# A megakernel's tail: where TensorE does the row sums of the first 32 tokens

**Trace summary.** One profiled execution on the slowest core, in us unless ns is written; L12 is line 12 of the kernel. 1 busy time (PEld: TensorE's weight loads), 2 busy tenths in 40 slices (PEclk: granted clock), 3 DMA queues, 4 the chain that ended last, 5 costly groups with the idle time before them and its releaser, 6 DMA issues.

```text
span 157.3 us, 3569 instructions; the slowest of 8 cores (153.7 to 157.3 us)
## 1 busy us (share of the span) xinstructions
PE 142.6 (91%) x995; PEld 126.9 (81%) x995; DVE 95.9 (61%) x226; ACT 77.0 (49%) x217; POOL 62.9 (40%) x89
## 2 busy tenths in 40 slices
PE   5889999988699999999999999889998979898882
PEld 5778999977598899999999998879796958757560
DVE  1274666717945834946844735937967667968571
ACT  3133088678363863354254564658502478950110
POOL 5056064660500030000020549998365799960000
PEclk9978999999999999999999999999999999999999
DMA  2999999920000000000000025000000016000000
GB/s 71 210 302 289 303 337 239 183 61 4 4 0 0 4 2 0 4 4 0 0 4 0 0 71 202 0 2 2 4 0 0 4 61 209 0 0 0 4 4 17
DMA packets 6289, 10.23 MB, mean 65 GB/s; under 512 B 925, under 2 KB 3902, under 8 KB 6142
## 3 DMA queue, kind: packets, MB, share of 16 engines
q1 hardware_dynamic: 6270, 10.00, 22.9%
HBM read 9.92 MB, written 0.08 MB: 64 GB/s over the span
## 4 chain that ended last, share of the span: by engine, by line
PE 45%; SPq 14%; issue 10%; DVE 8%; POOL 7%; DMA 7%; ACT 6%; POOLq 1%; DVEq 0%; ACTq 0%
PE bank L1329 9%; DMA bo_r<-bo 7%; PE bank L1310 6%; PE bank L1331 4%; PE bank L1380 4%; PE bank L1481 3%; ACT decay L756 3%; POOL decay L417 3%; SPq L509 2%; SPq L493 2%; PE bank L1289 2%; POOL rows L423 2%; PE bank L1292 2%; PE bank L1299 2%; PE bank L1295 2%
## 5 line engine op out<-in xcount | busy, mean ns | idle before, releaser
L1329 PE MATMUL bank<-rows,ptH 128*128 128x386 f32 (+1 forms) x104 | 34.0, 377 | 0.0
L727 ACT ACTIVATE ptH<-bank 128x384 fp32r<-128x384 f32 (+1 forms) x32 | 16.4, 519 | 20.5 <-PE bank L1310 20.3
L1331 PE MATMUL bank<-rows,ptL 128*128 128x194 f32 (+1 forms) x104 | 26.3, 253 | 0.0
L975 DVE TENSOR_TENSOR ptL<-bank,ptH 128x384 fp32r<-128x384 f32 (+1 forms) x32 | 18.7, 586 | 11.6 <-ACT ptH L727 11.6
L964 DVE TENSOR_REDUCE cmax<-bank 128x1 f32<-128x384 f32 (+2 forms) x32 | 18.0, 567 | 11.6 <-PE bank L1299 11.5
L1081 DVE TENSOR_TENSOR_SCAN state<-decay,bank 128x512 f32<-128x512 f32 x16 | 18.8, 1212 | 4.5 <-PE bank L1459 1.9
L1331 PEld LDWEIGHTS bank<-rows,ptL 128*128 128x128 f32 (+1 forms) x104 | 19.9, 191 | 0.0
L1329 PEld LDWEIGHTS bank<-rows,ptH 128*128 128x128 f32 (+1 forms) x104 | 19.6, 189 | 0.2
L719 ACT ACTIVATE prob<-bank,nmax 128x384 f32<-128x384 f32 (+2 forms) x32 | 17.3, 595 | 0.5 <-DVE nmax L968 0.5
L1481 PE MATMUL bank<-decay,ident 128*128 128x256 f32 x62 | 16.3, 392 | 1.0 <-DVE decay L1086 0.5
L1310 PE MATMUL bank<-ident,prob 128*128 128x128 f32 (+1 forms) x104 | 16.6, 276 | 0.3 <-DVE ptL L975 0.3
(11 more groups left out here) (253 smaller groups left out, 282.1 us busy)
## 6 DMA issues: line engine op xcount, KB each, us to landing
decay<-wq SPq DMA_DIRECT2D x4, 256.0 KB, 7.2
decay<-wk SPq DMA_DIRECT2D x4, 256.0 KB, 7.9
wo_s<-wo SPq DMA_DIRECT2D x1, 1024.0 KB, 13.4
bcr<-bc_scratch SPq DMA_DIRECT2D x2, 512.0 KB, 4.6
ct<-bc_scratch SPq DMA_DIRECT2D x2, 512.0 KB, 4.3
state<-ctxT SPq DMA_DIRECT2D x4, 192.0 KB, 5.8
bcr<-ctx SPq DMA_DIRECT2D x2, 288.0 KB, 9.1
state<-ctxT SPq DMA_DIRECT2D x2, 256.0 KB, 5.2
```

The source lines that it names most:

```text
L727: act.activation(ptH[i % PT_BUFS][:, 0:n, :], pt_of(t, g)[:, 0:n * P].rearrange("p (n q) -> p n q", n=n), ACT.Copy).then_inc(s_ptH, 1)
L975: dve.tensor_tensor(ptL[i % PT_BUFS][:, 0:n, :], pt_of(t, g)[:, 0:n * P].rearrange("p (n q) -> p n q", n=n), ptH[i % PT_BUFS][:, 0:n, :].b ...
L1329: pe.matmul(o_of(t)[:, 0:RW], ptH[i % PT_BUFS][0:m, k, :], rows[0:m, k0 + k, :], start=k0 + k == 0, stop=False)
L1331: last = pe.matmul(o_of(t)[:, 0:RH], ptL[i % PT_BUFS][0:m, k, :], rows[0:m, k0 + k, 0:RH], start=False, stop=k0 + k == KT - 1)
```

**Old kernel.**

- time, median of 3 runs: 159.12 us (158.15 to 162.21)
- the profiled execution's own time: 158.85 us
- span of its slowest core (core 5): 157.3 us (others 153.7 to 156.6)
- TensorE matmul / weight load busy: 142.6 us (91%) / 126.9 us (81%)
- VectorE / ScalarE / GpSimd busy: 95.9 us (61%) / 77.0 us (49%) / 62.9 us (40%)
- granted TensorE clock, last 60 us: 0.9 or more of full speed in every slice
- row sums (L1481), matmul busy: 16.3 us, 62 records of 392 ns

**Task.**

```python
x = x + xattn(layernorm(x), ctx)   # 64 tokens, 1601 keys, 16 heads of 64; output projection Wo
x = x + mamba(layernorm(x), ...)   # per token: dt, B, C from x; then the scan below; out_proj
x = x + ffn(layernorm(x), ...)     # weight and input quantized to FP6 blocks of 32

def step(h, inp):                  # over the 64 tokens, 256 channels, 64 states, float32
    dt, bt, ct, xt = inp
    dA = jnp.exp(dt[..., None] * A)
    h = dA * h + dt[..., None] * bt[:, None, :] * xt[..., None]
    y = jnp.einsum('mdn,mn->md', h, ct)      # the row sums over the 64 states
    return (h, y)
```

**Modification.** It moves the row sums of part 0 in TensorE's order. Nothing is added or taken away. Before, `reduce` 0 stood ahead of the last transposition of attention, and the two halves of `reduce` 1 around the last output projection. After, all eight stand behind `project` of part 1: 0, 1 and 2 ahead of `dtx_cols`, 3 ahead of the `u` products, and 4 to 7 between them. Before, `u` 4 to 7 of part 1 followed one another.

```diff
             project_out(last - 1)
-            tail(0, "reduce", 0)
             transpose_o(last)
             tail(0, "u", 5)
             tail(0, "u", 6)
             project_v(last)
             tail(0, "u", 7)
-            tail(0, "reduce_low", 1)
             project_out(last)
-            tail(0, "reduce_high", 1)
             tail(LAST, "project", 0)
+            tail(0, "reduce", 0)
+            tail(LAST, "fw", 0)
+            tail(0, "reduce", 1)
             tail(0, "reduce", 2)
-            tail(LAST, "fw", 0)
+            tail(LAST, "dtx_cols", 0)
             tail(0, "reduce", 3)
-            tail(0, "reduce", 4)
-            tail(LAST, "dtx_cols", 0)
-            tail(0, "reduce", 5)
             tail(LAST, "u", 0)
             tail(LAST, "u", 1)
-            tail(0, "reduce", 6)
+            tail(0, "reduce", 4)
             tail(LAST, "u", 2)
             tail(LAST, "u", 3)
+            tail(0, "reduce", 5)
+            tail(LAST, "u", 4)
+            tail(LAST, "u", 5)
+            tail(0, "reduce", 6)
+            tail(LAST, "u", 6)
             tail(0, "reduce", 7)
-            for i in range(4, 8):
-                tail(LAST, "u", i)
+            tail(LAST, "u", 7)
             tail(LAST, "rows", 0)
-            for i in (0, 1, 2, 3, 4, 5, 6, 7):
+            for i in range(8):
                 tail(LAST, "reduce", i)
```

**Effect.** Run time went up by 1.5%.

The changed kernel took 160.95 us, the median of 6 runs (159.95 to 162.36), against 158.63 us for the kernel before, the median of 6 runs on the same chip (158.04 to 162.21). The ratio is 1.0147, with a 95% interval of 1.0099 to 1.0196: slower by 1.5%, inside the 2% band and clear of noise. The forecast was 158.3 us and a small gain.

The account below looks back on a forecast made before the run. The prediction took a chain from the last attention tile into part 1 to set the end: 0.38 and 0.43 us won, 0.1 to 0.2 us given back, 0.6 to 0.7 us left; 158.3 us, 8 in 10 between 157.2 and 159.3 us.

Parts of the forecast that it names:

- Two pieces of part 0's row sums: `reduce` 0 with its skip term, 0.94 + 0.14 us, and the low half of `reduce` 1, 0.43 us, in TensorE's order.
- this chain: Around 116 to 122 us: last attention tile normalised, transposed and projected before part 1 can begin; claimed to set the end.
- The transposition was to come 0.38 us earlier: Last attention transposition, freed of `reduce` 0, was to begin when VectorE's `osb` is written: 117.28 instead of 117.66 us.
- The low half of `reduce` 1 was to give 0.43 us: It stood right ahead of the last output projection, whose operand was ready; moving it was to win 0.43 us.
- TensorE reaching the sums of part 1 about 1.9 us later: `reduce` 6 and 7 between later `u` products delay part 1's row sums; net of 0.8 us won, TensorE 0.1 to 0.2 us late.
- the gain of 0.8 us: Sum of 0.38 and 0.43 us, passed on to dt, decays, GpSimd's gates and the scan of part 1.
- The named way to the slower side: Chain's start doesn't move, two later row sums delay TensorE 1.9 us against the slack before the last gates: 159.7 us.

**Why the prediction was wrong.**

The main cause of the measured loss is TensorE's clock, which the prediction left at full speed. The row sums that the change moved had filled waits of TensorE. Without them it was idle 0.70 us ahead of the last transposition and, later, 0.58 us behind the last output projection. Between these two idle times ("holes") the granted clock fell from 2.4 to 1.2 GHz on all eight cores, for 10.2 to 13.7 us, and the tail from the output projection of the tile before the last to the last row sum grew from 30.3 us to between 32.7 and 34.2 us. With matmuls whose result nobody reads, as wide as the removed row sums and at the same three places, and the real work still in the changed order, the clock stayed at full speed, that stretch was 30.3 to 30.4 us again, and the time came back from 1.0147 of the kernel before to 1.0051 (interval 1.0006 to 1.0096). What is left of the loss lies outside that stretch and is open. The second hole cannot have set off the fall in the changed kernel, as it opens after it, but it matters too: with the first one filled, the clock still fell, on seven of eight cores behind the second; and with `reduce` 0 alone put back, which leaves the second (0.62 us) as the only new one, it fell on all eight cores in it or behind it, for 3.4 to 6.8 us.

Point by point:

- "Two pieces of part 0's row sums lie on this chain and are needed by nobody for another 20 us" was the reason to move them. It is right about the data and wrong about the engine: nobody needed the sums, but they kept TensorE busy where it would wait. That is the step that failed: the prediction put the cost of leaving TensorE idle there at nothing, and the runs showed a fall of the clock that cost 2.4 to 3.9 us on every core. The profile before had the signs: the transposition can't start before VectorE's `osb` at 117.13 us while TensorE was free of other work at about 116.6 us, and behind the last output projection TensorE can't go on with part 1 until VectorE has made `rc`. The prediction's own numbers give the first hole: 1.08 us of work taken away, 0.38 us counted as won, 0.70 us left idle. And the kernel before already has three calls of `keep_warm`, which issue matmuls whose result nobody reads.
- The transposition was to come 0.38 us earlier, at 117.28 instead of 117.66 us. The 117.66 us is where its own share of the chain of waits begins; the timeline has its start at 117.50 us, as it overlaps the row sum's last matmul. So it came 0.22 us earlier (1.70 instead of 1.92 us after the start of the preceding output projection), and most of that ended in front of `u` 7, the last input product of part 0, which waits for VectorE's scan and now waited 0.42 us instead of 0.26 us. With `reduce` 0 absent and the clock still full, the last output projection started 4.29 us into the tail; with `reduce` 0 in place, at 4.34 us. So of the 0.38 us, 0.05 us reached the output projection.
- The low half of `reduce` 1 was to give 0.43 us. It did: with only `reduce` 0 put back, the output projection started 0.44 us sooner (4.34 against 4.78 us), and the cores that lost their clock for only 3.4 us ended the last row sum 0.40 us sooner (29.9 against 30.3 us). An estimate from the start of the output projection at full clock, 4.29 against 4.78 us: the change would have been worth up to 0.5 us, not 0.8 us. No run shows that gain at the end of the kernel; with matmuls of the holes' size in the three places the clock held and the ratio was 1.0002 (0.9946 to 1.0058).
- TensorE reaching the sums of part 1 about 1.9 us later, less the gain of 0.8 us, was to give back 0.1 to 0.2 us. That sum has a slip: 136.5 us and 1.1 us are 137.6 us and not 137.4 us, which by the prediction's own terms makes it about 0.4 us given back and 0.4 us of gain left. The runs showed neither: at full clock and with the chain as long as before, TensorE reached the sums 1.44 us later and gave nothing back, as it still waited 0.17 us for VectorE's gate ahead of the last four.
- The named way to the slower side was that the chain doesn't start earlier and the two late row sums exceed the slack, 159.7 us. That isn't what happened either: the output projection did start earlier, the late sums cost nothing at full clock, and the loss came with the halved clock.

The rows show that a hole doesn't make a fall certain, and that its length alone doesn't decide. In the kernel before, one core waited 1.33 us ahead of an earlier tile's transposition and stayed at full speed; in another run a core lost its clock behind 1.47 us at that place, with the same code there. With the first row sum moved by a few places and all else as before, the hole was 0.70 us on every core of one execution; three cores kept the clock through it and ended at 154.2 to 155.0 us, four lost it for 13.7 us or more and ended at 159.0 to 160.2 us. With the first hole filled, the clock fell behind the next two (0.42 and 0.58 us), for 6.8 us on seven cores, and between them, for 10.2 us, on one, and the time was 1.0176 of the kernel before. With only the later part of the order changed, waits of 1.65 and 1.52 us opened ahead of `dtx_cols` and of the first `u` of part 1 (0.61 and 0.65 us in the kernel before, at full clock), the clock fell there, and the time was 1.0363. What decides between cores with the same holes is open.

The Trainium skill, in "TensorE: Matmul & The Clock Gate", section "Part 1: The HAM clock gate (the "warmup" mystery)", says that a clock gate passes half or all of the pulses, 1.2 or 2.4 GHz, by how busy the array has been recently; the trace agrees, with 0.50 and 1.00 as the granted levels on either side of the fall. The Trainium skill, on the same page, section "A second HAM failure mode: psum-queue depth-cycling", tells of a kernel in which frequent short idle times between groups of matmuls were enough to swing the clock between the levels; the trace agrees in that holes of 0.42 to 0.70 us were enough here, though each core shows one fall in the tail and no swinging.

Why 2.3 us in the median while the tails of four cores grew by 3.7 to 3.9 us: the time is that of the slowest core. The core that came to the tail last, at 115.04 us, was low for 10.2 us and its tail grew by 2.4 us; one that came at 113.89 us was low for 13.7 us, grew by 3.8 us and became the slowest.

**What to carry to other kernels.**

Work that nobody needs yet may still be holding TensorE's clock. Before moving it off a chain, list the waits that it covers, and price each opened hole at a possible fall of the clock behind it (3.4 to 17.1 us long in these runs) rather than at the hole's length; here an estimated gain of up to 0.5 us stood against a loss of 2.4 to 3.9 us. If the chain is really worth shortening, move only what leaves no hole, or fill the hole with a useless matmul of its size, which here held the clock but left no gain, and read the granted clock of every core in the stretch behind, as one core is not like another.

**What the runs showed of the hardware.**

- The fall lasts much longer than the hole ahead of it. TensorE shows matmuls in all of 124 to 128 us (4.00 of 4.00 us busy) and the clock is still 0.50; it came back 10.2 or 13.7 us after it fell, although the hole ahead of it was 0.70 us. The shortest falls in the tail, with milder orders, were 3.4 us and the longest 17.1 us.
- At the lower clock the same matmuls by the identity (128x256, four records) took 2.05 us instead of 1.11 us. VectorE's scans didn't change: a pair of them took 2.33 us at either level of TensorE's clock.
- One execution took 748.62 us whose matmuls took about four times as long (the first of each score group, L1289, 1.61 us on average, 0.40 us otherwise), at a granted clock shown as 1.000. It did not return in the thirteen other executions of the same kernel, and nothing in the trace says why.
